# First stage of an attention and expert kernel: unread products first, SiLU before folded weights, rows in three transfers, narrower waits

### What is the reference?

```python
h = jnp.concatenate([self_exp, neighbors], axis=-1)      # each row with its 4 predecessors
h = jax.nn.silu(h @ Wm1 + bm1) @ Wm2 + bm2
local_msgs = h.mean(axis=2)
q = mu @ Wq + bq; k = mu @ Wk + bk; v = mu @ Wv + bv
scores = jnp.einsum('bnd,bmd->bnm', q, k) / np.sqrt(D)   # causal, then the top 8 of each row, softmax
glob = jnp.einsum('bnm,bmd->bnd', attn, v)
return jnp.concatenate([local_msgs, glob], axis=-1) @ Wo + bo
x = _layernorm(x + attention(x))
x = _layernorm(x + experts(x))
```

### What was edited?

Seven products of a zeroed buffer, whose result nobody reads, stand at the head of TensorE's list. The first SiLU comes ahead of the copies of the folded weights, and the last chunk's key is stored ahead of the last SiLU. The input rows come in three transfers with a semaphore each, and the load of `wdn` waits for the last. The first three tiles of scores wait only for those readers that hold their own banks, the wait for two stored results moves from in front of the scores to the first transposes, and the slots of `pr` are rotated so that tile 0 has the one that no chunk used.

```diff
+        RLOADS = ((0, 2), (2, 4), (4, CHUNKS))
+        def place(u):
+            return (u + 2) % 3
...
+            sp.wait_ge(S_x[-1], 16)
             sp.dma_start(wdn[:], io["wdnT"]).then_inc(S_f, 16)
...
+            pe.wait_ge(S_padz, 1)
+            for _ in range(7):
+                mm(PS[:, 1, 0:P], pad[:, 0:D], pad[:, 0:D], start=True, stop=True)
             pe.wait_ge(S_p, 16)
             messages(0)
             messages(1)
...
-            qkv_freed(AHEAD_QKV * 3 - 2)
-            qkv_freed(AHEAD_QKV * 3 - 1)
-            for s in (S_pre, S_cs):
-                pe.wait_ge(s, CHUNKS)
 
             def scores(u):
                 (seq, i), w = ORDER[u], W[u]
+                if u == 0:
+                    pe.wait_ge(S_pre, CHUNKS - 1)
+                elif u == 1:
+                    pe.wait_ge(S_cs, CHUNKS - 1)
+                elif u == 2:
+                    pe.wait_ge(S_pre, CHUNKS)
+                    pe.wait_ge(S_cs, CHUNKS)
...
             def turn_probs(u):
-                i, slot = ORDER[u][1], u % 3
+                i, slot = ORDER[u][1], place(u)
+                if u == 0:
+                    qkv_freed(AHEAD_QKV * 3 - 2)
+                    qkv_freed(AHEAD_QKV * 3 - 1)
...
             for c in range(CHUNKS):
                 if c + 1 < CHUNKS:
                     store_message(c + 1)
+                if c == CHUNKS - 1:
+                    for n in early_qkv(c):
+                        store_qk(n, 4 + n % 2)
+                silu_messages(c)
                 if c == 0:
                     store_folded()
-                silu_messages(c)
-                for n in early_qkv(c):
-                    store_qk(n, 4 + n % 2)
+                if c < CHUNKS - 1:
+                    for n in early_qkv(c):
+                        store_qk(n, 4 + n % 2)
...
-            ve.memset(pad[:, 0:D], 0.0)
+            ve.memset(pad[:, 0:D], 0.0).then_inc(S_padz, 1)
...
             def basis(c):
 
                 dve.wait_ge(S_l, c + 1)
+                for k, (lo, hi) in enumerate(RLOADS):
+                    if c == lo:
+                        dve.wait_ge(S_x[k], 16)
...
-                if c == 2:
-                    dve.wait_ge(S_x, 16)
                 if c >= 2:
                     basis(c - 2)
...
-                if u == 0:
+                if u == 1:
                     dve.wait_ge(S_s2, CHUNKS)
...
-                ve.match_replace(pr[:, u % 3, 0:W[u]], top[:, s, :], score(s, W[u]), TAKEN).then_inc(S_mt, 1)
+                ve.match_replace(pr[:, place(u), 0:W[u]], top[:, s, :], score(s, W[u]), TAKEN).then_inc(S_mt, 1)
...
-            gp.dma_start(xres[:], io["mu"].rearrange("(t p) n -> p t n", p=P)).then_inc(S_x, 16)
+            mu = io["mu"].rearrange("(t p) n -> p t n", p=P)
+            for k, (lo, hi) in enumerate(RLOADS):
+                gp.dma_start(xres[:, lo * CT:hi * CT, :], mu[:, lo * CT:hi * CT, :]).then_inc(S_x[k], 16)
```

More of the change, by code:

```diff
@@ L176, in build @@
         S_w = sem("weights_loaded"); S_p = sem("message_weights_loaded"); S_pq = sem("query_key_weights_loaded"); S_col = sem("columns_loaded"); S_c = sem("constants_loaded"); S_f = sem("ffn_weights_loaded"); S_fu = sem("up_weights_loaded")
-        S_x = sem("x_loaded")
+        S_x = [sem(f"x_loaded{k}") for k in range(3)]
         S_xT = [sem(f"xT_loaded{k}") for k in range(4)]
@@ L198, in build @@
         S_tot = sem("totals_made"); S_tots = sem("totals_stored"); S_tab = sem("table_step"); S_taba = sem("first_tiles_tabled"); S_tabd = sem("tables_done")
-        S_padv = sem("pad_made"); S_padw = sem("pad_written"); S_wh = sem("up_rounded"); S_wl = sem("up_rest_made"); S_wrs = sem("router_scaled")
+        S_padz = sem("pad_zeroed"); S_padv = sem("pad_made"); S_padw = sem("pad_written"); S_wh = sem("up_rounded"); S_wl = sem("up_rest_made"); S_wrs = sem("router_scaled")
         S_g = [sem(f"rows_loaded{i}") for i in range(RING)]
@@ L909, in take8 @@
                     dve.wait_ge(S_tp, QUADS_BEFORE[u - 2])
-                ve.match_replace(pr[:, u % 3, 0:W[u]], top[:, s, :], score(s, W[u]), TAKEN).then_inc(S_mt, 1)
+                ve.match_replace(pr[:, place(u), 0:W[u]], top[:, s, :], score(s, W[u]), TAKEN).then_inc(S_mt, 1)
             def probs(u):
-                w, s = W[u], u % 3
+                w, s = W[u], place(u)
                 dve.wait_ge(S_mt, u + 1)
                 dve.wait_ge(S_ex, u + 1)
-                stt(pr[:, s, 0:w], pr[:, s, 0:w], TAKEN / 2, ex[:, s, 0:w], ALU.is_lt, ALU.mult).then_inc(S_pr, 1)
+                stt(pr[:, s, 0:w], pr[:, s, 0:w], TAKEN / 2, ex[:, u % 3, 0:w], ALU.is_lt, ALU.mult).then_inc(S_pr, 1)
             def recip_sum(u):
```

### What did one profiled run look like?

How to read it: one execution, slowest core, us unless ns; L and a number is a source line. 1 busy time by engine, 2 the same in 40 slices (tenths; PEclk the granted TensorE clock), 3 DMA queues, 4 the chain that set the end, 5 groups by cost and what they waited for, 6 DMA issues and landing times.

```text
span 332.4 us, 7232 instructions
## 1 busy us (share of the span) xinstructions
PE 274.3 (83%) x1654; PEld 208.8 (63%) x1654; DVE 247.2 (74%) x957; ACT 204.3 (61%) x556; POOL 178.7 (54%) x173
## 2 busy tenths in 40 slices
PE   3998958989997989797887998989999999994000
PEld 1555545668785657486775876768888888882000
DVE  0558659998776999989882676887777777773295
ACT  2567856567686778684854566545665566562094
POOL 0496880000044657156726455777777777776480
PEclk9999999999999979997996799999999999999555
DMA  6960000000001711001104452115444431110895
GB/s 204 362 181 2 0 0 2 2 0 2 1 26 41 261 68 41 16 27 40 43 24 109 105 121 67 59 48 125 110 123 116 115 102 48 45 51 25 287 313 157
DMA packets 26076, 28.87 MB, mean 87 GB/s; under 512 B 5029, under 2 KB 20647, under 8 KB 25652
## 3 DMA queue, kind: packets, MB, share of 16 engines
q1 hardware_dynamic: 19044, 15.19, 16.5%
q0 software_dynamic: 4848, 10.60, 9.8%
q10 hardware_dynamic: 2144, 2.62, 2.3%
HBM read 17.27 MB, written 11.58 MB: 87 GB/s over the span
## 4 chain that ended last, share of the span: by engine, by line
PE 48%; DVE 18%; issue 14%; POOL 9%; ACT 6%; DMA 3%; SPq 1%; ACTq 0%; DVEq 0%; POOLq 0%
PE PS L555 9%; PE PS L535 7%; POOL spare L1318 6%; PE PS L537 5%; PE PS L544 5%; PE PS L536 5%; PE PS L462 5%; PE PS L437 3%; POOL spare L1322 3%; PE PS L525 2%; DVE pr L916 2%; PE PS L449 2%; DVE st L1256 2%; PE PS L361 1%; PE PS L485 1%
## 5 line engine op out<-in xcount | busy, mean ns | idle before, releaser
L1345 POOL DMA_INDIRECT buckets<-rows,posi x64 | 65.5, 1023 | 89.1 <-DVE posi L1026 71.5
L1358 POOL DMA_INDIRECT expert_out<-sil,xg x39 | 38.3, 983 | 20.8 <-DVE sil L1151 10.4
L762 ACT ACTIVATE sg<-PS 128x256 f32<-128x256 f32 x71 | 27.2, 384 | 35.3 <-PE PS L537 35.2
L1132 DVE TENSOR_TENSOR hh<-PS,sg 128x256 f32<-128x256 f32 x71 | 30.1, 424 | 24.6 <-ACT sg L762 24.0
L555 PE MATMUL PS<-wdn,hT 128*128 x284 | 44.7, 281 | 0.7 <-DVE sil L1151 0.6
L462 PE MATMUL PS<-vp,pT 128*128 128x128 f32 x288 | 39.6, 285 | 3.8 <-DVE xres L928 3.0
L437 PE MATMUL PS<-kT,qT 128*128 128x512 f32 (+3 forms) x96 | 38.5, 513 | 3.4 <-ACT kT L650 2.7
L462 PEld LDWEIGHTS PS<-vp,pT 128*128 128x128 f32 x288 | 35.9, 198 | 5.6 <-issue 4.3
L555 PEld LDWEIGHTS PS<-wdn,hT 128*128 128x128 f32 x284 | 37.7, 193 | 1.7 <-issue 1.3
L1358 POOL DMA_INDIRECT expert_out<-pr,ex x32 | 31.3, 979 | 9.8 <-issue 8.2
L535 PE MATMUL PS<-spare,xgl 128*128 x71 | 35.9, 505 | 0.8
(11 more groups left out here) (175 smaller groups left out, 627.7 us busy)
## 6 DMA issues: line engine op xcount, KB each, us to landing
xg<-buckets SPq DMA_DIRECT2D x39, 65.5 KB, 2.4
ex<-buckets SPq DMA_DIRECT2D x32, 65.5 KB, 2.2
xres<-in_mu POOLq DMA_DIRECT2D x1, 2048.0 KB, 12.3
wup<-in_wupT SPq DMA_DIRECT2D x1, 2048.0 KB, 8.4
qT<-expert_out SPq DMA_DIRECT2D x8, 256.0 KB, 6.7
kT<-expert_out ACTq DMA_DIRECT2D x8, 256.0 KB, 7.4
out<-kT SPq DMA_DIRECT2D x8, 256.0 KB, 2.4
wup<-in_muT SPq DMA_DIRECT2D x1, 1024.0 KB, 9.6
```

Of the source, the lines that this page charges most:

```text
L762: ac(sg[:, j % 2, :], PS[:, 1 + j % 2, HIDDEN:2 * HIDDEN], ACT.Silu).then_inc(S_si, 1)
L1132: tt(hh[:, j % 2, :], PS[:, 1 + j % 2, 0:HIDDEN], sg[:, j % 2, :], ALU.mult).then_inc(S_h, 1)
L1345: gp.indirect_dma_start(buckets, bass.IndirectOffsetOnAxis(ap=posi[:, g % SLOTS, k, t:t + 1], axis=0), rows[:, g % SLOTS, t, k, :], None). ...
L1358: gp.indirect_dma_start(ydram, bass.IndirectOffsetOnAxis(ap=row_of(j)[:, D:D + 1].bitcast(I32), axis=0), out_of(j), None, bounds_check=PAI ...
```

### How fast was the old version?

| what | value |
|---|---|
| time, median of 3 runs | 331.39 us (331.03 to 332.48) |
| the profiled execution | 334.18 us, its span 332.4 us |
| busy over the span: PE, DVE, ACT, POOL | 83%, 74%, 61%, 54% |
| lowest granted TensorE clock in a fortieth of the span | 0.5 at the end, 0.7 in two slices on the way |
| chain that ended last: PE, DVE, issue, POOL | 48%, 18%, 14%, 9% |
| chain up to 80 us: POOL L1318, POOL L1322 | 23.7%, 11.2% |
| transfer of the input rows (L1312) | 2048 KB, 12.3 us to landing |

### Did it help?

New time over old: 0.9954, so close to no change.

In 20 runs each, the changed kernel took 330.76 us in the median and the kernel before 332.07 us: ratio 0.9954, 95% interval 0.9932 to 0.9977, so 1.5 us of gain, between 0.8 and 2.3. Repeated with 12 and 17 runs the ratio was 0.9962 (0.9934 to 0.9990). The forecast was 4.9 us.

A forecast was written before the change was run, and what follows sets the result against it. The first 50 us were taken as one eight-chunk pipeline ending in GpSimd's sums, with the attention waiting for the eighth. 4.3 + 1.0 - 0.4 = 4.9 us, so 331.4 - 4.9 = 326.5 us, range 324.5 to 329.0.

The forecast's parts named there:

- 4.3 us from the first stage: First 50 us, eight-chunk pipeline: 2.5 us from the earlier first SiLU plus 1.8 us from the input rows; eighth GpSimd sum at about 41.2 us.
- 1.0 us from scores that start earlier: Start of the attention: only the second top-eight removal waits for the eighth sum and first scores start sooner, 1.0 us more.
- the rest of the program: Everything behind the attention's start: claimed to hang on that start and move with it, by 4.9 us.
- The first SiLU ahead of the folded weights: First stage, ACT: first SiLU starts at about 10.6 instead of 13.07 us, 2.5 us earlier.
- The unread products: Head of TensorE: seven products bring the faster pace nearer, so the first add ends up to 0.9 us sooner.
- The rows in three transfers: First stage, DVE's wait for input rows until 23.36 us: a first quarter of the rows lands well before, worth 1.8 us.
- A further fall of the clock in the later stages: Later stages: a further 8 us slice at 0.7 costs some 2.5 us, three 7.5 us, giving 334 us; slower: chance 0.04.

### Why was the prediction wrong?

It forecast 4.9 us as 4.3 us from the first stage, plus 1.0 us from scores that start earlier, less 0.4 us, all handed on. The direction held; the measured gain was 1.5 us (ratio 0.9954, interval 0.9932 to 0.9977). Two steps failed, by about 2 us each: the 4.3 us were 2.07 to 2.73 us in three executions of the changed kernel, and a fall of TensorE's clock at the start of the attention, which the sum did not have, took 1.6 to 2.2 us.

**The clock: the rest of the program did not simply move with the attention's start.** In the first trace of the changed kernel the eighth GpSimd sum came 2.07 us early, but 15 us later, at the `probs` of the fifth attention tile, only 0.36 us of lead over the kernel before was left. With narrower waits the first two score products run in a gap that TensorE used to idle through, and from then on it is only busy in bits: 0.52 and 0.86 us of two 2 us windows. Its granted clock was 0.50 instead of 1.00 from 46.9 to 53.7 us, and the last projection took 2.04 instead of 1.13 us and the next scores 1.71 instead of 0.86 us, on the chain of waits. From the start of the last projection to that `probs` the program took 9.06 or 9.07 us in the four traces whose clock was at 1.00 there, among them the changed kernel with its idle stretches filled by fourteen unread products, and 10.71 to 11.33 us in the four whose clock was down: three of the changed kernel and one of the old kernel with the part on the scores alone (narrower waits, rotated slots, last key stored ahead of the last SiLU). So what the fall costs up to the fifth tile is shown. That kernel with the part on the scores alone was also slower in its time, ratio 1.0059 (1.0011 to 1.0107).

Two things about the clock stay open. Why it falls is shown only in part: it fell in all four traces with the narrow waits unfilled, but also in one of three with the old waits, where the changed kernel had only the part on the scores undone. There it lay earlier, from 43.2 to 46.6 us, and cost 0.04 us. And the gain in the whole time is not shown to come back without the fall: with the stretches filled the lead was 3.76 us in the traced run, but the ratio 0.9956 (0.9913 to 0.9999); with the part on the scores undone the lead was 2.96 us and the ratio 0.9936 (0.9902 to 0.9971). Neither is told apart from the changed kernel.

The Trainium skill ("TensorE: Matmul & The Clock Gate", "What's actually happening") describes a gate between these two levels that follows how busy the array has recently been, and that runs free of the kernel's start, so that its moment shifts from run to run; the trace agrees, with falls at different moments in three executions of one kernel.

**The 1.0 us for earlier scores** was there at first: the second removal of the top eight started 49.17 - 45.88 = 3.29 us early, 1.2 us more than the eighth sum. With the clock kept up, 0.5 us of it remained at the fifth tile (3.27 us of lead at the eighth sum, 3.76 us there). The other 0.7 us went to a collision: the first `probs`, 128x128, now runs beside GpSimd's second add and took 0.98 us instead of 0.28 us. The Trainium skill ("SBUF — State Buffer", "Who interferes with whom") says that DVE and GpSimd share a pair of ports as an exclusive lock; the row agrees, since it took 0.98 us in each kernel with the narrow waits, and 0.28 us in each without.

**The 4.3 us of the first stage was mis-sized.** In five executions with this first stage the eighth sum came 2.07, 2.13, 2.73, 3.00 and 3.27 us early. The sum had two terms, and the first relied in part on the unread products:

- The first SiLU ahead of the folded weights, with the unread products, was priced at 2.5 us, and this is the term that failed. The SiLU did start 2.36 us early. But the chunks behind it did not hang on it: TensorE worked without a break from 11 to 21 us before and after, and its projection set the first base addition once the rows were there. With the three transfers alone, none of this, the eighth sum already came 2.15 us early; the average of the five is 2.64 us, so the SiLU and the unread products are worth about 0.5 us together. That is an estimate from one execution against five that spread over 1.2 us. Which of the two gives it was not separated.
- The unread products were to bring up to 0.9 us. They did bring forward the first product pair, 1.02 instead of 1.92 us. But TensorE then stood idle for 1.79 us for the second piece of the input columns: its product began at 8.96 us, against 8.72 us in the kernel before. The five executions with this head show it as the bound: that product started at 7.74, 7.77, 8.22, 8.79 and 8.96 us, and the eighth sum 34.50, 34.74, 34.56, 34.59 and 34.48 us after it. So part of what the eighth sum gained was luck of the landing.
- The rows in three transfers were priced at 1.8 us and gave 2.15 us in one execution, with 0.3 us of uncertainty: a kernel with an unchanged first stage had its eighth sum 0.31 us early. This term held.

**A further fall of the clock in the later stages** was named as the way to a slower kernel. The mechanism was right, but it was looked for only where the clock dropped already, beyond 100 us. It came first at the joint that the change itself rearranged. It also came where it was looked for: in two of the three traces of the changed kernel the clock was down around 106 to 109 us, where that of the kernel before was at 1.00, and each lost 1.2 us of lead. The clock of the kernel before on its way was also lower than the table of its profile says: 0.7 in three of forty slices and 0.6 in one.

### What carries over to other kernels?

When a wait is narrowed so that a few products start early, look at what TensorE does afterwards: two products drawn ahead out of a dense block can leave it busy only in bits, and if its clock then falls by half, the fall lies on work that all wait for. Read the granted clock in 2 us windows around each rearranged joint, not as a mean over the span, and follow one instruction through both traces to see where a lead is lost. A term for an engine that starts earlier only counts if no other engine is busy without a break in that stretch; here one check of TensorE's windows would have removed most of 2.5 us. And a lead in one trace is not a gain in the time: here the medians did not follow the leads closely.

### What did the runs show of the hardware?

- The same idle stretch of TensorE, 2.71 us ahead of the first scores, left the granted clock at 1.00 in the kernel before and was followed by 0.50 in the changed kernel with its old waits put back; that fall cost 0.04 us. Falls that covered the last projection and the scores behind it cost 1.6 to 2.3 us (10.71 to 11.33 us for a stretch that took 9.07 us at 1.00).
- A `probs` of 128x128 on VectorE took 0.98 us beside GpSimd's add in five traces, and 0.28 us without it in three.
- GpSimd's issue of the input rows took 1.89 us as one transfer and 3.18 us as three, about 0.65 us for each further one, and in the changed kernel its first sum waited behind it until 14.16 us.
- The landing of the second piece of the input columns let its product start anywhere from 7.74 to 8.96 us in five executions of the same instructions ahead of it, a spread of 1.2 us that went through to the attention.
